# Count matrix of a graph network: one tile per turn on VectorE, run numbers loaded in pieces

**Trace summary.** How to read it: one execution, slowest core, us unless ns; L and a number is a source line. 1 busy time by engine, 2 the same in 40 slices (tenths; PEclk the granted TensorE clock), 3 DMA queues, 4 the chain that set the end, 5 groups by cost and what they waited for, 6 DMA issues and landing times. The chain is left out here.

```text
span 5047.2 us, 99701 instructions
## 1 busy us (share of the span) xinstructions
PE 3439.6 (68%) x26404; PEld 2630.3 (52%) x26405; DVE 2851.2 (56%) x7069; ACT 932.1 (18%) x2122; POOL 2093.4 (41%) x2644
## 2 busy tenths in 40 slices
PE   3455178777776979989889944555555556666666
PEld 3444123232234979979889833334444444444455
DVE  5455788776676553421332245555566666666675
ACT  1222112455553021210001100000000000000002
POOL 4566510000000021111110167777777777777770
PEclk6555599888888999999999955555555555555557
DMA  3000000111113514444444422222223333333330
GB/s 139 0 0 0 2 15 26 46 53 53 58 53 122 201 59 145 142 149 164 175 163 161 134 58 63 67 67 69 69 68 72 71 72 75 75 75 75 75 79 20
DMA packets 173664, 404.76 MB, mean 80 GB/s; under 512 B 47902, under 2 KB 109481, under 8 KB 172809
## 3 DMA queue, kind: packets, MB, share of 16 engines
q1 hardware_dynamic: 52409, 259.35, 14.5%
q10 hardware_dynamic: 69360, 91.59, 6.7%
q0 software_dynamic: 51680, 51.82, 5.9%
HBM read 359.52 MB, written 43.07 MB: 80 GB/s over the span
## 5 line engine op out<-in xcount | busy, mean ns | idle before, releaser
L702 POOL DMA_INDIRECT scr<-ptable,src_i x1566 | 1522.3, 972 | 481.7 <-issue 398.3
L671 POOL COPY late<-late 128x256 f32<-128x256 f32 (+1 forms) x65 | 25.8, 398 | 2006.1 <-POOLq L669 2006.1
L1157 PE MATMUL ps_front<-stat_w,scr 128*128 128x392 fp8e4 x2064 | 497.7, 368 | 315.0 <-PEq L1161 288.0
L1052 PE MATMUL ps_front<-scr,arena 128*128 128x192 bf16 x7203 | 613.4, 248 | 65.2 <-PEq L1050 65.2
L1052 PEld LDWEIGHTS ps_front<-scr,arena 128*128 128x128 fp8e4 x7203 | 601.8, 99 | 75.2 <-issue 73.0
L922 ACT ACTIVATE arena<-arena 128x384 f32<-128x384 f32 x309 | 161.5, 523 | 1860.1 <-ACTq L921 1860.1
L1670 DVE TENSOR_TENSOR scr<-scr,late 128x384 bf16<-128x384 f16 x1024 | 362.6, 354 | 240.1 <-DVEq L1669 228.3
L1157 PEld LDWEIGHTS ps_front<-stat_w,scr 128*128 128x128 bf16 x2064 | 189.4, 105 | 589.6 <-issue 553.2
L974 PE MATMUL ps_front<-arena 128*128 (+1 forms) x930 | 176.7, 363 | 438.0 <-PEq L972 438.0
L974 PE MATMUL ps_back<-arena 128*128 x924 | 175.5, 363 | 398.1 <-PEq L972 398.1
L1052 PE MATMUL ps_front<-arena 128*128 128x192 bf16 x4802 | 406.0, 248 | 23.0 <-PEq L1050 23.0
(11 more groups left out here) (368 smaller groups left out, 5176.1 us busy)
## 6 DMA issues: line engine op xcount, KB each, us to landing
arena<-a_dram SPq DMA_DIRECT2D x245, 784.0 KB, 4.3
arena<-low_dram ACTq DMA_DIRECT2D x309, 192.0 KB, 3.2
a_dram<-arena SPq DMA_DIRECT2D x49, 784.0 KB, 3.3
arena<-in_e32g ACTq DMA_DIRECT2D x309, 96.0 KB, 3.1
scr<-ptable,src_i POOLq DMA_INDIRECT x1566
arena<-in_e16p SPq DMA_DIRECT2D x1, 13387.5 KB, 35.1
x<-in_x_nm SPq DMA_DIRECT2D x1, 1664.0 KB, 8.0
out_nm<-x SPq DMA_DIRECT2D x1, 1664.0 KB
```

What stands on the lines that cost most here:

```text
L702: pool.indirect_dma_start(grow[:, g % RING, j, :], None, ptable, bass.IndirectOffsetOnAxis(ap=src_i[:, g * GC + j:g * GC + j + 1], axis=0) ...
L1052: last = pe.matmul(ps_z[b % 2][:, 0:3 * H], amat[b][:, i, :], hsp[k % 2][:, i, :], start=(i == 0), stop=(i == NT - 1))
L1157: return pe.matmul(bank_w[i][:, 0:WC], oh_lo[u][:, j, :], oh_hi[u][:, j, :], **{"start": False, "stop": False, **flags})
```

**Old kernel.**

| engine | busy us | share of the span |
|---|---|---|
| TensorE, products | 3439.6 | 68% |
| TensorE, weight loads | 2630.3 | 52% |
| VectorE | 2851.2 | 56% |
| GpSimd | 2093.4 | 41% |
| ScalarE | 932.1 | 18% |

**Computes.**

```
h = jnp.maximum(_layernorm(x), 0.0)
x = x + layer(h, edges, weights)          # four layers

agg = jax.ops.segment_sum(x[src], dst, num_segments=N)   # the sum that all layers share
```

**Patch.** VectorE's loop has one tile per turn; the buffer's offset is worked out in a register (`at`) in place of a constant. The table is laid out so that VectorE loads `lo` and `more` of two windows (four values) ahead of every second window. TensorE loads `more` of four windows ahead of every fourth one, from a table of its own. ScalarE's part is as before.

```diff
-        win_tab = x_flat[0:1, 0:2 * NW].bitcast(i32).rearrange("o (t a w) -> o t a w", a=2, w=WT)
+        win_tab = x_flat[0:1, 0:2 * NW].bitcast(i32).rearrange("o (t q a w) -> o t q a w", q=WT // 2, a=2, w=2)
...
+        more_row = scr[0:1, NT * F16:NT * F16 + NW].bitcast(i32)
+        more_tab = more_row.rearrange("o (t q w) -> o t q w", q=WT // 4, w=4)
...
-        def load_windows(eng, t, first):
+        def load_runs(eng, words, lims):
 
             _, vals = nc.values_load_multi_w_load_instructions(
-                win_tab[0:1, ds(t, 1), first:2, :].rearrange("o t a w -> o (t a w)"), engines=[eng.engine],
-                min_val=0, max_val=CH, skip_runtime_bounds_check_because="chunk numbers and counts")
-            lim = [(0, CH - 1), (0, GWMAX - 1)][first:]
-            vals = [nc.s_assert_within(r, *lim[k // WT], skip_runtime_bounds_check_because="the search bounds it")
+                words, engines=[eng.engine], min_val=0, max_val=CH,
+                skip_runtime_bounds_check_because="chunk numbers and counts")
+            return [nc.s_assert_within(r, 0, lims[k // (len(vals) // len(lims))],
+                                       skip_runtime_bounds_check_because="the search bounds it")
                     for k, r in enumerate(vals)]
-            return [(k % GF, GF + k % 2, k, *vals[k::WT]) for k in range(WT)]
...
             def build_tile(t, dense=False):
 
                 if True:
-                    for i, rest, _, more in load_windows(pe, t, 1):
+                    for k in range(WT):
+                        if k % 4 == 0:
+                            mores = load_runs(pe, more_tab[0:1, ds(t, 1), k // 4, :].rearrange("o t w -> o (t w)"),
+                                              (GWMAX - 1,))
+                        i, rest, more = k % GF, GF + k % 2, mores[k % 4]
                         pe.wait_ge(s_winf[i], 1)
                         pe.sem_inc(s_winf[i], -1)
...
-            def build_tile(t, b, dense=False):
+            def build_tile(t, dense=False):
                 v.wait_ge(s_keys, 1)
                 v.sem_inc(s_keys, -1)
-                for i, rest, k, lo, more in load_windows(v, t, 0):
+                at = nc.s_assert_within(v.snap((t & 1) * CHP), 0, CHP, skip_runtime_bounds_check_because="one of two buffers")
+                for k in range(WT):
+                    if k % 2 == 0:
+                        runs = load_runs(v, win_tab[0:1, ds(t, 1), k // 2, :, :].rearrange("o t a w -> o (t a w)"),
+                                         (CH - 1, GWMAX - 1))
+                    i, rest, lo, more = k % GF, GF + k % 2, runs[k % 2], runs[2 + k % 2]
+
                     def group(c, u):
...
-                                        keys[:, ds(c + b * CHP, GW), :].unsqueeze(2).broadcast_to([P, GW, P // 2, 2]),
+                                        keys[:, ds(c + at, GW), :].unsqueeze(2).broadcast_to([P, GW, P // 2, 2]),
...
-            v.tensor_copy(win_tab[:, :, 0, :], first_row.rearrange("o (t w) -> o t w", w=WT))
-            link(v.tensor_copy(win_tab[:, :, 1, :], end_row.rearrange("o (t w) -> o t w", w=WT)))
-            link(v.tensor_scalar(win_tab[:, :, 1, :], win_tab[:, :, 1, :], 14, None, ALU.arith_shift_right))
+            link(v.tensor_copy(more_row, end_row))
+            link(v.tensor_scalar(more_row, more_row, 14, None, ALU.arith_shift_right))
+            v.tensor_copy(win_tab[:, :, :, 0, :], first_row.rearrange("o (t q w) -> o t q w", q=WT // 2, w=2))
+            link(v.tensor_copy(win_tab[:, :, :, 1, :], more_row.rearrange("o (t q w) -> o t q w", q=WT // 2, w=2)))
             v.sem_inc(s_build, 2)
-            with v.Fori(0, DENSE // 2) as i:
-                build_tile(i * 2, 0, True)
-                build_tile(i * 2 + 1, 1, True)
-            with v.Fori(DENSE // 2, NT // 2) as i:
-                build_tile(i * 2, 0)
-                build_tile(i * 2 + 1, 1)
-            build_tile(NT - 1, 0)
+            with v.Fori(0, DENSE) as t:
+                build_tile(t, True)
+            with v.Fori(DENSE, NT) as t:
+                build_tile(t)
```

**Estimate beforehand.** The count matrix, about 625 to 1550 us, was taken as the bound, with VectorE, TensorE and ScalarE in a pipeline. Savings of 154 us and some 10, less 15, gave 5049 - 149 = 4900 us, between 4850 and 5040.

**Outcome.** The kernel now needs 5.4% more time.

The changed kernel takes 5319.26 us (median of 8 runs, 5316.04 to 5320.0), the kernel before 5047.82 us (8 runs, 5044.51 to 5049.69). The ratio is 1.0538, 95% interval 1.0526 to 1.0549: 5.4% slower.

What follows compares the result with a forecast made beforehand.

Steps and rivals of the forecast that it cites:

- The time is won or lost in the building of the count matrix, at VectorE's gaps: Count matrix, 625 to 1550 us: VectorE stands 6.25 and 2.13 us before alternate tiles, while TensorE runs dry.
- The jump of 3.0 us is a fetch of code that the long body has pushed out: VectorE's jump back: 3.0 us from branch to next instruction, read as fetching code pushed out by two unrolled tiles.
- A body half as long jumps back without a fetch: VectorE's loop with one tile per turn: the jump back of 3.0 us should need no fetch.
- The worst way, 49 jumps of 3 us and some 5080 us: Shorter VectorE body still not held: 49 jumps for 24, 75 us more, loads half won; slower given 0.08.
- Loads of four values hide behind VectorE's operations: Inside a tile: seven later loads cost VectorE's sequencer 0.15 us a window, behind 0.64 us of operations.
- One tile per turn gains: Start of each tile: some 0.8 us of 4.2 us gaps stay, 3.4 saved, 154 us over 45 tiles.

Runs made afterwards that it cites:

- the first kernel: The changed kernel with four idle instructions on VectorE ahead of its sparse loop: 5041.94 us, 0.9985 of the kernel before.
- the second: The changed kernel itself, one tile per turn with split loads, against the kernel before: 5319.26 us, ratio 1.0538.

**Why the prediction was wrong.**

I forecast 4900 us; the kernel took 5319 us. The main cause is the place in the program of VectorE's loop over tiles 4 to 48, the sparse loop. VectorE's code is transferred in blocks of 128 instructions, 8 KB. The loop's body of 261 instructions touches four blocks, begins two instructions before the end of the first, and is fetched anew in every turn: VectorE stands 7.44 us before each tile, and 1.13 us where the code is at hand. With four idle instructions put ahead of the loop and nothing else changed the kernel took 5042 us, 277 us less, and the packets of code transfers fell from 266 to 46; with 128 of them, one whole block, it took 5333 us again.

Point by point:

- *The time is won or lost in the building of the count matrix, at VectorE's gaps.* Right: this stage took 269.4 us more (919.9 to 1189.3 us), and what follows it lasted as long as before (3498.7 and 3497.4 us).
- *The jump of 3.0 us is a fetch of code that the long body has pushed out.* Right: where the body touches three blocks the jump takes 0.25 us and no transfer comes with it.
- *A body half as long jumps back without a fetch.* This is the step that failed. I went by length alone. 261 instructions can touch three blocks or four; here it was four, the one fetched ahead is a fifth, and the body is lost each turn: five transfers a turn and a jump of 3.5 us. The loop over the four dense tiles, 341 instructions in three blocks, was kept. The trace before had six transfers of 8 KB per turn of two tiles, so that blocks could be seen in it, but no loop there that shows where the limit lies; a miss deserved more chance than I gave it.
- *The worst way, 49 jumps of 3 us and some 5080 us.* Right in kind, too small. Besides the jump (3.5 us) there is a second stall of 2.95 us, since the loop begins two instructions before the end of a block, and the transfer of the next one starts only 1.3 us after these two have run (1313.4 against 1312.1 us). Before, the next block was needed only 64 instructions into the body, behind a load of 2.97 us, and no stall shows.
- *Loads of four values hide behind VectorE's operations.* Failed as well, at a smaller price. VectorE's sequencer has no slack: between two windows' waits it needs 0.62 us for its own six instructions (1317.55 to 1318.17 us), and the pair of operations takes 0.64. A load of four is 0.34 us, 0.5 us with its address and the steps between, so two windows take 1.71 us and not 1.29. That is 2.9 us for seven loads a tile, against 1.75 us saved by the shorter first load. With VectorE's loads put back whole, in the same loop of one tile per turn, the kernel took 4982 us, 60 us below the one whose code was only moved.
- *One tile per turn gains.* Right where its body is kept, but by less than forecast: with whole loads the stage is 851.6 us against 919.9. VectorE's gap at the start of a tile is 2.73 us there, against a mean of 4.19 before: 1.46 us a tile, where I had forecast 3.4.

The sum over the stage, from four kernels: one tile per turn with whole loads -68.3 us (919.9 to 851.6), VectorE's loads split +59.5 (851.6 to 911.1), the code's place +278.2 (911.1 to 1189.3), together +269.4. TensorE's loads by fours are in the first of these terms and were not run apart.

The Trainium skill, page "Runtime: NRT & Kernel Launch", section "Instruction fetch mechanics", gives most engines 512 instructions (32 KiB) of instruction memory, and says that a taken branch to a target outside the window at hand makes the engine wait for a DMA. The traces agree in kind and in size: four blocks of 8 KB are 32 KB. They differ in the unit. The page has pages of 256 instructions and a window of two; with those, by an estimate from the page's figures, a body of 261 instructions moved by 128 would have touched three pages in one case and two in the other, but in both VectorE stood 7.4 us before a tile and took five transfers a turn. Here the measurement decides: blocks of 128.

**What to carry to other kernels.**

Where a loop's body on VectorE is of a few hundred instructions, they are to be counted: where its head and its branch stand against blocks of 128 instructions decided here over 277 us, and any edit ahead of it moves them. By the rule that fits these runs (three blocks are kept, four are not) a body of up to 257 instructions is safe anywhere, one of more than 384 nowhere, and between them the place decides; this is worked out, and no run stands at either edge. The trace shows it at once, as microseconds between the loop's branch and its first instruction and as packets on the code queue; a few idle instructions ahead of the loop test it. Before small register loads are spread over a loop, compare the time between the sequencer's waits with the time of the operations: at 0.62 against 0.64 us nothing fits in.

**What the runs showed of the hardware.**

- Bodies on VectorE that touched three blocks of 128 instructions were kept (341, 261 and 247 instructions; jumps of 0.2 to 0.3 us), bodies that touched four or five were fetched each turn (261, 505 and 533; 2.8 to 3.5 us from branch to first instruction), with one transfer of 8 KB per block touched and one more.
- After such a jump the next block is not on its way at once: the changed kernel stood a second time, 2.95 us, after two instructions. The split loads in the loop of two tiles stood 2.02 us before the window that begins 34 instructions behind the loop's head, which is where the next block begins.
- In the loops of two tiles the load that followed a fetched jump was longer: 2.97 us for 32 values in place of 2.10, and 0.92 us for four in place of 0.34. In the changed kernel, where it came behind the second stall, it was 0.35 us. Why is open.
- A load of registers took 0.34 us for 4 values and 2.10 us for 32 on VectorE, so about 63 ns a value and 0.09 us apart from them; it is one instruction, and what comes behind it in the sequencer waits.
- With pauses of TensorE of 1.2 us at each tile the granted clock stayed at 1.00 from 1000 to 1450 us; with pauses of 7.5 us it was 0.79. A product's mean over the stage was 329 ns in the first kernel and 377 ns in the second.
